# Exp products on half the array, paired over two banks that keep one mask, in a fused attention and feed-forward kernel

**Trace summary.** How to read it: one execution, slowest core, us unless ns; L and a number is a source line. 1 busy time by engine, 2 the same in 40 slices (tenths; PEclk the granted TensorE clock), 3 DMA queues, 4 the chain that set the end, 5 groups by cost and what they waited for, 6 DMA issues and landing times.

```text
span 177.5 us, 2905 instructions
## 1 busy us (share of the span) xinstructions
PE 152.6 (86%) x926; PEld 83.6 (47%) x929; DVE 136.9 (77%) x341; ACT 101.8 (57%) x176; POOL 90.7 (51%) x177
## 2 busy tenths in 40 slices
PE   4786888999999999999997999989857595898572
PEld 0565525445455555564534455444434154475451
DVE  1697897965985988989979985936389979889922
ACT  2312668743763563564563476367775779599750
POOL 3652835429449518792491600401054896889710
PEclk9999999999999999999999999999999879699999
DMA  5789970000000000000000000000000000010011
GB/s 170 110 277 349 357 296 4 0 4 0 4 2 2 0 6 0 0 2 2 4 2 0 0 6 0 0 2 6 0 0 0 0 2 0 21 44 30 30 59 59
DMA packets 7678, 8.19 MB, mean 46 GB/s; under 512 B 1136, under 2 KB 7280, under 8 KB 7664
## 3 DMA queue, kind: packets, MB, share of 16 engines
q1 hardware_dynamic: 7232, 7.62, 13.8%
q10 hardware_dynamic: 432, 0.39, 0.7%
HBM read 6.90 MB, written 1.05 MB: 45 GB/s over the span
## 4 chain that ended last, share of the span: by engine, by line
PE 57%; DVE 22%; ACT 7%; issue 6%; POOL 5%; DMA 2%; DVEq 0%; POOLq 0%; ACTq 0%
PE ps_pv L966 8%; PE ps_max L939 7%; PE ps_exp L952 7%; PE ps_exp L953 6%; PE ps_max L940 6%; PE ps_b L926 4%; DVE wg_raw L787 3%; PE ps_max L1072 3%; PE ps_a L876 2%; PE ps_exp L1074 2%; DVE xn L714 2%; DVE xn L629 2%; DVE hmx L794 2%; DMA X<-in_x 2%; PE ps_b L1094 2%
## 5 line engine op out<-in xcount | busy, mean ns | idle before, releaser
L497 ACT ACTIVATE PT<-ps_exp 128x512 f32<-128x512 f32 x64 | 37.9, 595 | 27.8 <-PE ps_exp L953 27.8
L663 DVE TENSOR_REDUCE mx<-ps_max 128x4 f32<-128x512 f32 x64 | 43.0, 686 | 11.0 <-PE ps_max L940 10.4
L939 PE MATMUL ps_max<-mask_q,id_b 128*128 128x512 bf16 x64 | 24.5, 383 | 1.7 <-DVE mx L663 1.7
L952 PE MATMUL ps_exp<-mask_k,id_b 128*128 128x512 bf16 x64 | 24.3, 380 | 0.1
L953 PE MATMUL ps_exp<-QA,KZ 128*128 128x512 f16 x64 | 24.3, 379 | 0.0
L940 PE MATMUL ps_max<-KZ,QA 128*128 128x512 f16 x64 | 24.3, 379 | 0.0
L378 POOL TENSOR_SCALAR var<-mv 128x1 f32<-128x1 f32 x8 | 1.8, 223 | 35.7 <-DVE mv L709 35.7
L444 POOL TENSOR_TENSOR wu_raw<-wg_raw,lnw_bc 128x1024 f32<-128x1024 f32 (+1 forms) x8 | 17.8, 2223 | 2.8 <-DVE wg_raw L787 2.8
L966 PE MATMUL ps_pv<-PT,V 128*32 128x512 f32 x128 | 17.0, 605 | 0.5 <-ACT PT L497 0.5
L1072 PE MATMUL ps_max<-wgT,xqT 128*128 128x512 bf16 x29 | 10.6, 445 | 5.9 <-DVE wg_raw L787 5.7
L939 PEld LDWEIGHTS ps_max<-mask_q,id_b 128*128 128x128 bf16 x64 | 6.3, 98 | 15.8 <-issue 6.3
(11 more groups left out here) (168 smaller groups left out, 343.3 us busy)
## 6 DMA issues: line engine op xcount, KB each, us to landing
wg_raw<-in_L_ffn_w_gate SPq DMA_DIRECT2D x1, 1024.0 KB, 10.2
wu_raw<-in_L_ffn_w_up SPq DMA_DIRECT2D x1, 1024.0 KB, 11.7
wd_raw<-in_L_ffn_w_down SPq DMA_DIRECT2D x1, 1024.0 KB, 11.4
out<-Y SPq DMA_DIRECT2D x8, 128.0 KB, 1.7
X<-in_x SPq DMA_DIRECT2D x1, 768.0 KB, 8.4
C<-in_ctx SPq DMA_DIRECT2D x1, 768.0 KB, 10.2
lnw_bc<-in_L_ffn_ln_weight SPq DMA_DIRECT2D x1, 512.0 KB, 9.8
X<-in_x SPq DMA_DIRECT2D x2, 128.0 KB, 3.3
```

Source lines behind the costliest of these rows:

```text
L497: a.activation(PT[:, e % 8, :], ps_exp[:, e % 2, :], ACT.Exp, scale=SC).then_inc(exp_done, 1)
L663: v.reduce_max(mx[:, b % 2, :, pl], ps_max[:, n % 2, :].rearrange("p (j k) -> p j k", j=NJ), AX_X).then_inc(max_read, 1)
L939: mm(dst, id_b[:, :], mask_q[:, b, :].unsqueeze(1).to_broadcast([P, NJ, P]), start=True, stop=False)
L952: mm(dst, id_b[:, :], mask_k[:, b, :].unsqueeze(1).to_broadcast([P, NR, P]), start=True, stop=False)
```

**Old kernel.**

| what | us |
|---|---|
| median of three runs (lowest, highest) | 180.68 (179.61, 182.2) |
| span of the profiled execution (its own time is not recorded) | 177.5 |
| busy: TensorE / VectorE / ScalarE / GpSimd | 152.6 / 136.9 / 101.8 / 90.7 |
| first score product for the maxima starts | 17.86 |
| first SiLU of the feed-forward part starts | 129.23 |

**Task.**

```python
def _L0_xattn_ref(X, encoder_output, causal_mask, padding_mask, Wq, bq, Wk, bk, Wv, bv, Wo, bo):
    ...
    scores = jnp.einsum('bgrqd,bgkd->bgrqk', q, k) / jnp.sqrt(jnp.float32(HD))
    scores = jnp.where(causal_mask[None, None, None, :, :], -jnp.inf, scores)
    scores = jnp.where(padding_mask[:, None, None, None, :], -jnp.inf, scores)
    w = jax.nn.softmax(scores, axis=-1)
    out = jnp.einsum('bgrqk,bgkd->bgrqd', w, v)
    ...
    return out @ Wo.T + bo

def _L0_ffn_ref(x, w_gate, w_up, w_down, ln_weight):
    ...
    h = jax.nn.silu(bit_linear(x, w_gate)) * bit_linear(x, w_up)
    h = rms_norm(h, ln_weight)
    return bit_linear(h, w_down)
x = x + _L0_xattn_ref(_layernorm(x, axis=-1), ctx_2048, ...)
x = x + _L0_ffn_ref(_layernorm(x, axis=-1), ...)
```

**Modification.** Score products on half of the array, and what goes with them.

For the exponentials of a batch, two banks are opened by one mask product each and then hold all four pairs of key heads in turn. Bank n belongs to array rows 64n to 64n+63. The first product of a pair adds the head of an even group; the next adds `KD`, which has the keys of the odd group and the negated keys of the even one, so that the bank turns from one head to the other; ahead of the second half of the heads a product with `KU`, the negated keys of the odd group, takes the last head out. ScalarE reads both banks of a pair before the next pair's products go in. GpSimd makes `KD` and `KU`, and four DMA transfers for a batch place the keys in `KZ`.

The same diff moves other work. x, the context and all weights come in transposed from the host, also as `XT` and `CT`; the mean and the scale of the first norm are applied around the projection and not to x. The transposes of x, context and weights go. Clipping and final rounding of the weights become one Sign on ScalarE, the centring and rounding of the second norm go from VectorE to GpSimd, integer codes are transposed as float16, and a quarter of the multiplication with the norm's weights goes from GpSimd to VectorE. Schedules of the last batches are put earlier.

```diff
+        KD = sb("KD", [P, NBUF, NHH, P], F16)
+        KU = sb("KU", [P, NBUF, P], F16)
...
+        PAIR = {}
+        for t in SLOTS:
+            for i, b, p in ((4, t - 1, 0), (6, t - 1, 1), (0, t - 2, 2), (2, t - 2, 3)):
+                if 0 <= b < B:
+                    PAIR[t, i] = (b, p)
+
...
+            def place_k(f):
+
+                sp.wait_ge(a_free, a_use("kt", f) + 1)
+                if f >= NBUF:
+                    sp.wait_ge(exp_full, 8 * (f - NBUF) + 8)
+                for j in range(NJ):
+                    rows = slice(Q * j, Q * j + Q)
+                    sp.dma_start(KZ[rows, f % NBUF, :, j, :], kS[rows, f % 2, :, :]).then_inc(k_land[f % 2], 16)
+
...
+            def turn_k(f):
+                if f == 0:
+                    pool.wait_ge(b_free, b_use("kt", 0) + 1)
+                    pool.wait_ge(v_ones, 10)
+                else:
+                    pool.wait_ge(a_free, a_use("kt", f) + 1)
+                if f >= NBUF:
+                    pool.wait_ge(exp_full, 8 * (f - NBUF) + 8)
+                g.tensor_scalar(KU[:, f % NBUF, :], kS[:, f % 2, 0, :], leave[:, 0:1], None, ALU.mult)
+                g.tensor_scalar(KD[:, f % NBUF, :, :], kS[:, f % 2, :, :], turn[:, 0:1], None, ALU.mult).then_inc(kd_ready, 1)
+
...
+            def centre_x1(b):
+                pool.wait_ge(rs2_ready, b + 1)
+                if b >= 2:
+                    pool.wait_ge(sx_ready, b - 1)
+                g.tensor_scalar(xn2[:, b % 2, :], X1[:, b, :], mv2[:, b, 0:1], rs2[:, b:b + 1],
+                                ALU.subtract, ALU.mult).then_inc(y_ready, 1)
+
+            def quant_x(b):
+                pool.wait_ge(sx_ready, b + 1)
+                if b >= 2:
+                    pool.wait_ge(a_full, a_use("xq", b - 2) + 1)
+                g.tensor_scalar(xy[:, b % 2, :], xn2[:, b % 2, :], rsx[:, b:b + 1], ROUND + CODE, ALU.mult, ALU.add).then_inc(xy_ready, 1)
+
...
-                cols = slice(0, HALF) if n == B - 1 else slice(0, I)
+                cols = slice(0, HALF if n == B - 1 else WCOL)
...
+            def evac_k(f):
+                dve.wait_ge(a_full, a_use("kt", f) + 1)
+                if f >= 2:
+                    dve.wait_ge(kd_ready, f - 1)
+                if f >= 3:
+                    dve.wait_ge(k_land[f % 2], 64 * ((f - 1) // 2))
+                v.tensor_copy(kS[:, f % 2, :, :].rearrange("p a k -> p (a k)"), a_h[:, 0:NHH * P]).then_inc(a_free, 1)
...
-            def evac_k(f):
-                bank, full, free, uses = front("kt", f)
-                dve.wait_ge(full, uses + 1)
-                if f >= NBUF:
-                    dve.wait_ge(exp_full, 8 * (f - NBUF) + 8)
-                for j in range(NJ):
-                    rows = slice(Q * j, Q * j + Q)
-                    last = v.tensor_copy(KZ[rows, f % NBUF, :, j, :],
-                                         bank[rows, :].bitcast(F16)[:, 0:NHH * P].rearrange("p (a k) -> p a k", a=NHH))
-                last.then_inc(free, 1)
...
-            def quant_x(b):
-                dve.wait_ge(rs2_ready, b + 1)
-                y = xn2[:, b % 2, :]
-                after(v.tensor_scalar(y, X1[:, b, :], mv2[:, b, 0:1], rs2[:, b:b + 1], ALU.subtract, ALU.mult))
-                after(v.tensor_reduce(amx[:, b:b + 1], y, AX_X, ALU.max, apply_absolute_value=True))
...
-            def clip_w(n):
-                dve.wait_ge(w_round, n + 1)
-                v.tensor_scalar(wpart(n), wpart(n), ROUND - 1.0, ROUND + 1.0, ALU.max, ALU.min).then_inc(w_clip, 1)
...
             def h_max(n):
-                if n == B - 1:
-                    after(v.tensor_tensor(hw[:, n % 2, HALF:I], hh_[:, n % 2, HALF:I], lnw_bc[:, HALF:I], ALU.mult))
+                if n == 0:
+                    dve.wait_ge(in_lnw, 16)
+                if n >= 2:
+                    dve.wait_ge(hy_done, n - 1)
+                    dve.wait_ge(hy_act, n - 1)
+                cols = slice(HALF if n == B - 1 else WCOL, I)
+                after(v.tensor_tensor(hw[:, n % 2, cols], hh_[:, n % 2, cols], lnw_bc[:, cols], ALU.mult))
...
+            def project_q(f):
+                if f <= 2:
+                    pe.wait_ge((in_xt0, in_xt1, in_xt)[f], 16)
+                if f == 0:
+                    pe.wait_ge(wq_ready, 1)
...
+                    last = mm(ps_a[:, 0:H], XT[:, f, k, :], wqT[:, k, :], start=(k == 0), stop=(k == KB - 1))
...
-            def xc_T(f):
...
-                for k in range(KB):
-                    T.transpose(bank[:, P * k:P * k + P], xn[:, f % 2, P * k:P * k + P], id_f[:, :])
-                for k in range(KB):
-                    last = T.transpose(bank[:, P * (KB + k):P * (KB + k) + P], C[:, f, P * k:P * k + P], id_f[:, :])
...
-            def exp_scores(e):
-                b, gi = e // 8, e % 8
-                bf = b % NBUF
-                h, j = gi // NJ, gi % NJ
-                if gi == 0:
+            def exp_scores(b, p):
+                h = p // 2
+                if p == 0:
                     pe.wait_ge(m_land[b % 2], 16 * (b // 2 + 1))
-                if e >= 2:
-                    pe.wait_ge(exp_done, e - 1)
-                dst = ps_exp[:, e % 2, :]
-                mm(dst, id_b[:, :], mask_k[:, b, :].unsqueeze(1).to_broadcast([P, NR, P]), start=True, stop=False)
-                mm(dst, KZ[:, bf, h, j, :], QA[:, bf, NR * h:NR * h + NR, :].rearrange("p r k -> p (r k)"),
-                   start=False, stop=True).then_inc(exp_full, 1)
-
-            def pv(u):
-                b, h = u // 2, u % 2
-                pe.wait_ge(exp_done, 4 * u + 4)
+                    pe.wait_ge(kd_ready, b + 1)
+                if 8 * b + 2 * p:
+                    pe.wait_ge(exp_done, 8 * b + 2 * p)
+                if p == 0:
+                    for n in range(2):
+                        mm(ps_exp[:, n, :], id_b[:, :], mask_k[:, b, :].unsqueeze(1).to_broadcast([P, NR, P]), start=True, stop=False)
+                if p == 2:
+
+                    for n in range(2):
+                        half = slice(2 * Q * n, 2 * Q * n + 2 * Q)
+                        mm(ps_exp[:, n, :], KU[half, b % NBUF, :], QA[half, b % NBUF, 0:NR, :].rearrange("p r k -> p (r k)"),
+                           start=False, stop=True, skip_group_check=True)
+                for n in range(2):
+                    half = slice(2 * Q * n, 2 * Q * n + 2 * Q)
+                    queries = QA[half, b % NBUF, NR * h:NR * h + NR, :].rearrange("p r k -> p (r k)")
+                    if p % 2 == 0:
+                        mm(ps_exp[:, n, :], KZ[half, b % NBUF, h, 2 * n, :], queries, start=False, stop=True,
+                           skip_group_check=p > 0).then_inc(exp_full, 1)
+                    else:
+
+                        mm(ps_exp[:, n, :], KD[half, b % NBUF, h, :], queries, start=False, stop=True,
+                           skip_group_check=True).then_inc(exp_full, 1)
+
...
+                if i == 2 and (t, i) in PAIR:
+                    exp_scores(*PAIR[t, i])
...
+                if i != 2 and (t, i) in PAIR:
+                    if (t, i) == (1, 4):
+                        pe.wait_ge(mask_k_ready, 1)
+                    exp_scores(*PAIR[t, i])
...
             def h_T(n):
-                if n:
-                    pe.wait_ge(ht_free, n)
+                if n >= 2:
+                    pe.wait_ge(ht_free, n - 1)
-                    col = P * (i % (IB // 2))
-                    last = T.transpose(ps_pv[:, i // (IB // 2), col:col + P], hy[:, n % 2, P * i:P * i + P], id_f[:, :])
+                    last = T.transpose(ps_pv[:, n % 2, :].bitcast(F16)[:, P * i:P * i + P],
+                                       codes(hy[:, n % 2, P * i:P * i + P]), id_h[:, :])
...
+    padding = _np.asarray(inputs["mask_BxS2_bk0"]).view(_np.uint8)
+    B, S, H = x.shape
+    tokens = lambda v: _np.asarray(v).reshape(B, S, H // 128, 128).transpose(3, 0, 2, 1)
...
+    layout = {"x": x, "xT": tokens(x), "cT": tokens(inputs["ctx_2048"]),
+              "masks": _np.stack([causal, causal.T], axis=1), "padding": padding, "padT": padding.T,
+              "wq": blocks(inputs["L0_xattn_Wq"]), "wkv": blocks(wkv), "biases": biases, "wo": blocks(wo),
+              "wg": blocks(inputs["L0_ffn_w_gate"]).reshape(128, -1), "wu": blocks(inputs["L0_ffn_w_up"]).reshape(128, -1),
+              "wd": blocks(inputs["L0_ffn_w_down"]).reshape(128, -1), "lnw": inputs["L0_ffn_ln_weight"]}
```

More of the change, by code:

```diff
@@ L220, in xattn_ffn @@
                 if 0 <= b < B:
[L221 to L231, removed]
+                    A_AT[t, i] = (kind, b)
@@ L232, in xattn_ffn @@
+            if 0 <= t - 1 < B:
+                B_AT[t, 0, 0] = ("m", t - 1)
+        for b in range(B):
+            A_AT[XQ_STEP[b]] = ("xq", b)
+            B_AT[AT_STEP[b] + (1,)] = ("at", b)
+            B_AT[O_STEP[b] + (2,)] = ("o", b)
+            B_AT[N_STEP[b] + (3,)] = ("n", b)
         a_uses = {use: n for n, (_, use) in enumerate(sorted(A_AT.items()))}
-        FRONT_AT = {**A_AT, **B_AT}
```

(190 more changed lines are left out.)

692 lines of the change are left out of this document (262 added, 430 removed).

**Predicted.** TensorE was taken to bound the attention, VectorE and ScalarE the feed-forward part. Gains of 13 us in slots, about 5 at the start, some 4 from ternary transposes and about 3 at the hand-over gave 180.7 - 25 = about 155 us (144 to 166).

**Effect.** Run time went down by 4.6%.

The changed kernel takes 173.03 us (median of four runs, 171.13 to 173.25), the kernel before 180.66 beside it. The medians differ by 7.6 us and not by the 25 that were forecast; the ratio is 0.954, with a 95% interval of 0.947 to 0.961: faster by 4.6%. An execution that is over 1.5% longer than the fastest of its kernel counts as slow and is left out of a ratio, so a ratio can differ from that of two medians. The profiled execution took 173.14 us, its span is 171.3.

The account below looks back on a forecast made before the run.

Parts of the forecast that it names:

- the start: Before the first score product, at 17.86 us: it no longer waits for weight and x transposes, gaining about 5 us.
- the attention slots: Seven slots: each falls from 13.2 us to between 10.8 and 11.9, taken as 11.3, giving back 13 us.
- the ternary transposes: In the last slots: these transposes leave with their evacuations, gaining some 4 us.
- the hand-over: Last batches passing to the feed-forward part: centring on GpSimd and earlier schedules give about 3 us.
- the feed-forward part: Its periods are held by VectorE and ScalarE, whose work there hardly changes, so no gain was counted.
- TensorE paces the attention: In the attention: TensorE is busy all 10.00 us of a window, VectorE 8.54, so TensorE sets the pace.
- The exp streams of a slot: In each slot: sixteen streams cost 3.4 us; twelve cost 2.5 one after the other, 1.5 with halves side by side.
- The transposes of x and context: In each slot on TensorE: they go, saving 0.44 us.
- The way to the other side: TensorE waits for both exponentials between pairs: 32 pairs at 1.2 us add 38 us, about 194; held unlikely, slower 0.03.

**Why the prediction was right in direction and wrong in size.**

The forecast was 155 us, between 144 and 166, as the sum of four gains: 5 us at the start, 13 in the attention slots, 4 from the ternary transposes, 3 at the hand-over to the feed-forward part. Measured were 173.03 us, against 180.66 before. In the spans of the two profiled executions 6.2 of the 25 us came about. Of the 18.8 that are missing, 7.6 belong to the hand-over, 7.2 to the slots with the ternary transposes, 3.6 to the start and 0.4 to the feed-forward part.

**That the kernel gets faster because TensorE paces the attention was right, and is the main cause of the measured gain.** The seven slots between the transposes of the first and of the last batch's maxima fell from 87.3 to 77.4 us. With the exp products alone put back to the full array they took 84.1 us: of the 9.85 us, 6.7 are the pairing of half-array products, and the rest of the change brings about 3. The halves do run side by side: two streams of 64 rows and 512 columns took 0.23 us from start to start, about as long as one stream of 128 rows (0.21 or 0.22). That agrees with the Trainium skill, TensorEngine Tiling (Array Packing), Key Properties, which has the row tiles of the array work independently and in parallel.

**The size of the slots' gain was wrong: 17 us were forecast, 9.85 measured.** The forecast gave 1.9 us for each of seven slots, and 4 more for the ternary transposes. It took one slot of 13.2 us for all seven, while the trace before has a mean of 87.3 / 7 = 12.5, and a middle slot after takes 11.96 and not 11.3. The exp streams of a slot, 3.4 us before, were to cost 1.5; in that middle slot they cost about 2.2, an estimate from the distances between starts, as most changes between 64 and 128 rows add 0.1. A half-array pair costs 0.32 us instead of 0.23 when a full-array product follows, and two mask products ahead of a pair took 0.53 (63.02 to 63.55) and not 0.43. The same section of that page says that a change of the tiling mode drains the engine; the 0.1 us at each change agree with it. The other work that left was overrated too. The transposes of x and context, 0.44 us a slot, did go, but in four of the seven slots transposes of the feed-forward part's integer codes came in, which cost 0.6 us in a middle slot with the wait ahead of them: with the exp products put back, a middle slot took 13.11 us, against 13.20 before. And the ternary transposes had held TensorE for 1.8 us in these slots (four groups of eight at 0.45 us), and 0.9 in the last.

**The hand-over was wrong in sign, and is the largest part of what is missing.** It was counted as a gain of 3 us and became a loss of 4.6: from the transpose of the last maxima to the first SiLU, 19.3 us against 14.7. The change's earlier schedule put transposes of batches 4 to 6 into TensorE's order between the last exp products, ahead of their inputs, and TensorE waited 5.2 us around that slot. With only these early steps taken out, the stretch from the transpose of the last maxima to the last exponentials fell from 17.1 to 11.1 us (11.2 in the kernel before), the granted clock stayed at 1.00 and not 0.80, and the kernel took 169.43 us. Even so the first SiLU came 14.5 us after that transpose, against 14.7 before, so no run shows the gain of 3 us. The clock, at the lower of its two levels for part of this slot (eight products that take 1.00 us took 1.46), is about half of the loss up to the last exponentials: with 20 useless products put into the waits, the clock stayed at 1.00 and the same stretch took 14.1 us. The heavier full-array products had the same effect: clock 1.00, and 14.45 us. So in these executions the pairing lost 2.7 of its 6.7 us in the last slot. The size varies: with the weight loads issued later, and the last slot's work the same, the clock was 0.89 and the stretch took 15.6 us. With the early steps out nothing is given back: there the full-array products made the kernel 6.6 us slower by the ratios.

**The start was half right.** The first maxima product came 6.3 us sooner (forecast 5), but slot 0, from there to the transpose of batch 0's maxima, took 14.3 us and not 9.4, so 1.4 us were left. The forecast had counted the earlier start as if this slot could keep it. In that slot TensorE waited 1.7 and 1.6 us for GpSimd's splits, which now stand behind GpSimd's new products `KU` and `KD` of batch 0 (0.6 and 0.9 us), and 1.3 us for keys of batch 1 on their way through DMA; its clock was 0.76. The low clock is not needed for it: with the early steps taken out the slot took 14.1 us at a clock of 1.00, and TensorE waited 3.2 us there for the same keys. No single one of the waits was shown to be the cause. With the keys of batch 1 placed by VectorE the slot ended at the same time, 25.7 us, with a clock of 0.79 and 2.1 us of waiting for VectorE instead. With the weight loads issued after the keys it ended at 27.6, but that edit brought a new wait of 2.1 us. GpSimd's order in this slot was not tried, so the cause stays open.

**The feed-forward part stayed as forecast**, 48.7 us from the first SiLU to the end against 48.3, though its busy times changed (GpSimd from 30.8 to 33.7, VectorE from 37.3 to 35.0).

**The way to the other side didn't come about.** It had TensorE stand still for each pair's exponentials, at 1.2 us a pair, for 38 us in all. In a middle slot TensorE is busy 11.74 of 11.96 us.

**What to carry to other kernels.**

When a stage gets lighter for the engine that paced it, work that had been put early for other reasons may become the wait: an engine in program order stands before an early transpose whose input is late, with all that is behind it. Put such a step where its input is surely there, and look at the last round of a pipelined loop by itself, as nothing is left there to fill a wait. And add up a saving over the rounds as the trace has them, first and last ones too, not one middle round times their number; a lead at the start counts only as far as the first round can keep it.

**What the hardware showed that was not expected.**

- TensorE gave back part of a saving through its clock. With the same early steps, the full-array products had a granted clock of 1.00 in the last slot, the paired ones 0.80 (0.89 in another run); and 20 useless products shortened the stretch by 3.1 us, although by 0.215 us each they should cost 4.3, an estimate.
- A change between half-array and full-array products cost about 0.1 us each way. The kernel before shows the same between products of 128 and of 32 columns: 0.31 us and not 0.21 from an exp product to the transpose behind it (62.66 to 62.97).
- Four 16 KB transfers that place keys took 7.06 us on the chain of waits to land in the first slot, with the DMA engines busy at a share of 0.91; the median of all such transfers is 1.8. Yet taking these four away did not end the slot sooner (25.67 against 25.87).
